# Filling matmuls counted per batch, and engine orders whose rounds differ, in an eight-core decoder kernel

## What was changed

The front's four strings of digits are replaced: each still gives every lane the same number of stages, but single stages stand at other places, and the eight rounds are no longer copies of one another. In the own part the strings of PE, ACT and DVE are new, and the number of filling matmuls in front of a stage is now given per batch (a digit for each of the core's four batches: round 0 lanes 0 and 1, then round 1 lanes 0 and 1). `fill` takes the round and the lane for that, and more stages have a count: the own part's 196 fillings in front of stages become 154; the 6 ahead of the first stage stay. All computing instructions stay the same. The strings of pool, act and dve are left out below, as are the other calls of `fill`, all of the same form.

```diff
 ORDER = {
...
     "pe": (
-        "0011000010110211023001130110012011302201313201323100131222020310231301122013233020321031231003212130"
-        "1320123023023302301212021332132212033200320310231130321102300113011001201130220131320132310013122202"
-        "0310231301122013233020321031231003212130132012302302330230121202133213221203320032031023113032110230"
-        "0113011001201130220131320132310013122202031023130112201323302032103123100321213013201230230233023012"
-        "1202133213221203320032031023113032110230011301100120113022013132013231001312220203102313011220132330"
-        "2032103123100321213013201230230233023012120213321322120332003203102311303211023001130110012011302201"
-        "3132013231001312220203102313011220132330203210312310032121301320123023023302301212021332132212033200"
-        "3203102311303211023001130110012011302201313201323100131222020310231301122013233020321031231003212130"
-        "1320123023023302301212021332132212033200320310231130321102300113011001201130220131320132310013122202"
-        "0310231301122013233020321031231003212130132012302302330230121202133213221203320032031023113032110230"
-        "0113011001201130220131320132310013122202031023130112201323302032103123100321213013201230230233023121"
-        "22332132223323232333"
+        "0101000310012101102003110110012011302210313201323100211322023012031320112013233200312031321320210331"
+        "2010230230123302101322021332132210233020302310321310231102013013101002101103221033120132310112203202"
+        "3010013321212013230302321031231032013321102023023201330210321202133213221303200230312032131032110230"
+        "0113011001201103202131301233210023121202013210031213102332030232103123103221303101202302301230323101"
+        "2201233123221302320030231032131032110203011301100120113021203312012031321032102320103213120120132330"
+        "0232031213013220113012312030223030323102210213321322120330023203103213102311020301130110021011301202"
+        "3312013320120213120203132013101201233230203120313212032011330120232031203302310122021332132212033020"
+        "3023103213103211032001130110012011322010313120332012013213220102130203112013323002132031321320130312"
+        "0120230232031032310122021332132212023300320310321310321102300113011020101103212031032132310012123202"
+        "3010321203112013233020312031231032103120132102302203303123012202331231221023300232031032131023110203"
+        "0113011001201103210231302133210210321202031031232110201332320032103123100321233101202320231032103312"
+        "23233212232332323323"
     ),
...
-                    keep_warm(b[u], fill(stage))
+                    keep_warm(b[u], fill(stage, it, s))
...
             "pe": (
-                "0000000100001000100100101000100100010100101000110101001010110101100101010001011010100110100110110110"
-                "1100101010100101010010001010011001010101011010011010011110101010011101010011010110010101111111101011"
-                "111111111111"
+                "0100100110100000100001000100100100001001001001010001001010101101000101101010101010001101010110110101"
+                "0010101100101101010010100111000101101000010010110010101101101011001111111001111101111110110110101011"
+                "111110101011"
             ),
...
-        CFILL = {"lna": 2, "lnav": 2, "conv": 5, "alpha": 3, "X0": 1, "W0": 2, "W1": 3, "W3": 2, "W4": 2, "S": 1,
-                 "norm1": 4, "lngv": 2, "yS0": 2, "yOT": 2, "lny": 3, "lnyv": 3, "lnf": 4}
-        fill = lambda stage: CFILL.get(stage, 0)
+        CFILL = {"lna": "3420", "lnav": "2424", "conv": "2242", "alpha": "3000", "M": "1001", "T0": "0003", "W0": "0101",
+                 "X1": "1000", "W1": "0231", "W2": "2001", "W3": "0002", "X4": "1002", "A": "1000", "W5": "0212",
+                 "S": "0101", "Oi": "0230", "norm1": "2003", "bc": "0203", "lngv": "1212", "yq": "1113", "yOT": "1014",
+                 "yAT": "0432", "lny": "1153", "lnyv": "0152", "fc": "1133", "pj": "0212", "lnf": "1132", "lnfv": "3331"}
+        def fill(stage, it, s):
+
+            return int(CFILL.get(stage, "0" * OWN)[it * LANES + s])
+
...
-                        keep_warm(b[2], fill("conv"))
+                        keep_warm(b[2], fill("conv", it, s))
...
```

More of the change, by code:

```diff
@@ L120 @@
     "pool": (
-        "0011000111223322332300110123232300011010011122233322332300110123232300011010011122233322332300110123"
-        "2323000110100111222333223323001101232323000110100111222333223323001101232323000110100111222333223323"
-        "0011012323230001101001112223332233230011012323230001101001112223332233230011012323230123"
+        "0101032001131222332301010123223300011010011122323322332300111022332300011010011122233322332301001123"
+        "2323000110100111223323223323001011232332000110100111223233223323001011223323000111000111223323223323"
@@ L124 @@
+        "0010112323320001110001112232332223330011102323320001101001112233232233230100112232330123"
     ),
     "pe": (
-        "0011000010110211023001130110012011302201313201323100131222020310231301122013233020321031231003212130"
-        "1320123023023302301212021332132212033200320310231130321102300113011001201130220131320132310013122202"
-        "0310231301122013233020321031231003212130132012302302330230121202133213221203320032031023113032110230"
-        "0113011001201130220131320132310013122202031023130112201323302032103123100321213013201230230233023012"
@@ L138 @@
+        "0120230232031032310122021332132212023300320310321310321102300113011020101103212031032132310012123202"
+        "3010321203112013233020312031231032103120132102302203303123012202331231221023300232031032131023110203"
+        "0113011001201103210231302133210210321202031031232110201332320032103123100321233101202320231032103312"
+        "23233212232332323323"
     ),
     "act": (
-        "0010101001112002321130300121103221330100122100313210120213332001312003212310312230320230310221013302"
@@ L141 @@
[L141 to L145, removed]
@@ L146 @@
-        "2001312003212310312230320230310221013302122101330203123231132002321130300121103221330100122100313210"
-        "1202133320013120032123103122303202303102210133021221013302031232311320023211303001211032213301001221"
-        "0031321012021333200131200321231031223032023310221332122332323233"
+        "0010110003111020221130300121130223130102012103301120210123330201312232013031022130302201330221013320"
+        "1221031302031232311032021321030301211032231301010221300311202102133032013123201321030212303022033012"
@@ new lines @@
+        "2101330212210133002312321312030232113030012110322133010012210013311102022333200131232020131301223030"
+        "2233010122013302122101320303123231132002321130300121130221330010212310301212010213330203112320021130"
+        "3122303022303102201133021221013300231232311320023211303002111302231300120121303012100112233320013122"
+        "0320311302123030223301022011330122210133002321323110320322113030012113021233010021321013012021012333"
+        "0201312320123103022130320203310220113301222101303203213213132002321130302011103221330100212130301010"
@@ L149 @@
+        "2211233320013123020213103122302302330102203131021221013302031232131320023211303001211032231301020121"
+        "0303112201021333200131230202311302123023203312233012223133223323"
     ),
     "dve": (
-        "0010101011200321130210313202001311200211330021123030112322330220313220313202033112012303120113200321"
-        "1302103132020013112002113300211230301123223302203132203132020331120123031201132003211302103132020013"
-        "1120021133002112303011232233022031322031320203311201230312011320032113021031320200131120021133002112"
@@ L154 @@
[L154 to L157, removed]
+        "0011001011200231130210312302010311202130130021132030121223330220313223013202103312012303102112003231"
@@ new lines @@
+        "1302013123020103112020131300211230301122323302203132231320012033120123031201120303211302013123020103"
+        "1120211033002113230102122333022031322103320201331201230312011203032113021031220300131120201133002112"
+        "3030112223330220331223130210230312013203120311200321130120312203010311202011330021312003112322330220"
+        "3132213032023103120123031203112003211302103123023100112200131300211320301212323302203130223130221303"
+        "2101230310231120023113010231320200131122001313002112303011232233021203322303120213031201230310211203"
@@ L158 @@
+        "032113021031230200131122103013002131200311232233022033122313220331232323"
     ),
@@ L491, in pe_attention @@
             if stage == t + "OT":
-                keep_warm(b[1], fill(stage))
+                keep_warm(b[1], fill(stage, it, s))
                 pe.wait_ge(ph.act[s], ph.AC.upto(it, t + "O"))
@@ L497, in pe_attention @@
             if stage == t + "AT":
-                keep_warm(b[2], fill(stage))
+                keep_warm(b[2], fill(stage, it, s))
                 pe.wait_ge(ph.dve[s], ph.DV.upto(it, t + "out"))
@@ L1159, in decoder @@
             "pe": (
```

(40 more changed lines are left out.)

## The program it belongs to

```python
x = _layernorm(x + _L0_attn_ref(x, ...))      # min-GRU scan, 16-head window attention, gated feed-forward
x = _layernorm(x + _L0_xattn_ref(x, ctx_768, ...))   # 16-head cross attention
x = _layernorm(x + _L0_ffn_ref(x, ...))       # linear layers quantised by the maximum over the whole tensor
x = _layernorm(x + _L1_attn_ref(x, ...))      # gated delta rule: state S, chunks of 64, 16 heads
x = _layernorm(x + _L1_xattn_ref(x, ctx_768, ...))   # 16-head cross attention
x = _layernorm(x + _L1_ffn_ref(x, ...))       # relu squared, spiking steps
```

```python
def quant_act_uint8(x):
    s = jax.lax.stop_gradient(jnp.maximum(jnp.max(x), EPS)) / 255.0
    q = jnp.clip(jnp.round(x / s), 0.0, 255.0) * s
```

## The kernel as it stood

| what | value |
|---|---|
| runs | 1006.55, 1007.31, 1121.06 us |
| the profiled execution, its own time | 1006.99 us |
| its span (core 0, the slowest) | 1005.2 us; the cores lie between 1000.7 and 1005.2 |
| mean granted TensorE clock of the cores | 0.98 to 0.984 of full speed |
| PE (TensorE matmul) busy | 924.0 us (92%), 10514 matmuls |
| DVE (VectorE) busy | 682.0 us (68%) |
| ACT (ScalarE) busy | 595.2 us (59%) |
| POOL (GpSimd) busy | 211.2 us (21%) |
| filling matmuls (line L333) | 202, 61.4 us busy |

### One profiled run, no edit

One profiled execution on the slowest core, in us unless ns is written; L12 is line 12 of the kernel. 1 busy time (PEld: TensorE's weight loads), 2 busy tenths in 40 slices (PEclk: granted clock), 3 DMA queues, 4 the chain that ended last, 5 costly groups with the idle time before them and its releaser, 6 DMA issues. The chain is left out here.

```text
span 1005.2 us, 24997 instructions; the slowest of 8 cores (1000.7 to 1005.2 us)
## 1 busy us (share of the span) xinstructions
PE 924.0 (92%) x10514; PEld 649.3 (65%) x10514; DVE 682.0 (68%) x1353; ACT 595.2 (59%) x1461; POOL 211.2 (21%) x454
## 2 busy tenths in 40 slices
PE   4999899999999999999999999997588998989987
PEld 3677577666767767766676776774245756566563
DVE  1687888779778777777977877776846444546433
ACT  3556766676675676667667567664644534545332
POOL 3311431240231233134124123311002020020200
PEclk9999999999999999999999999999869999999998
DMA  4600000000000000000000000000000000000000
GB/s 96 204 11 12 2 4 12 9 4 12 10 1 6 14 5 4 13 8 5 12 8 2 8 15 2 2 1 3 4 1 3 3 6 6 4 5 3 3 2 6
DMA packets 21584, 13.30 MB, mean 13 GB/s; under 512 B 9440, under 2 KB 19744, under 8 KB 21472
## 3 DMA queue, kind: packets, MB, share of 16 engines
q1 hardware_dynamic: 21472, 11.70, 4.4%
HBM read 11.43 MB, written 0.26 MB: 12 GB/s over the span
## 5 line engine op out<-in xcount | busy, mean ns | idle before, releaser
L453 DVE TENSOR_REDUCE m_front<-banks 128x4 f32<-128x512 f32 x256 | 174.8, 683 | 37.8 <-PE banks L384 26.7
L455 DVE TENSOR_TENSOR zels_front<-banks,m_front 128x512 f32<-128x512 f32 x256 | 177.1, 692 | 8.8
L433 ACT ACTIVATE PT_front<-banks 128x512 f32<-128x512 f32 x256 | 146.9, 594 | 54.7 <-PE banks L397 53.5
L397 PE MATMUL banks<-ident,zels_front 128*128 128x128 f32 x1024 | 155.3, 280 | 9.1 <-DVE zels_front L455 8.2
L397 PEld LDWEIGHTS banks<-ident,zels_front 128*128 128x128 f32 x1024 | 114.1, 141 | 56.3 <-DVE zels_front L455 35.9
L384 PE MATMUL banks<-Kbd_front,qT_front 32*128 32x512 f32 x512 | 135.6, 645 | 4.2 <-ACT PT_front L433 3.4
L618 ACT ACTIVATE rstd_front<-banks,eps 128x128 f32<-128x128 f32 x160 | 58.8, 367 | 48.3 <-PE banks L782 22.4
L406 PE MATMUL banks<-PT_front,V_front 128*32 128x128 f32 x2048 | 72.4, 277 | 2.1 <-ACT PT_front L433 1.8
L1198 POOL TENSOR_TENSOR PT<-zels,unit 128x512 f32<-128x512 f32 x20 | 25.5, 1276 | 225.9 <-ACT zels L1572 189.0
L446 DVE TENSOR_TENSOR Kbd_front<-banks,headmask 128x512 f32<-128x512 f32 x64 | 44.1, 689 | 40.7 <-PE banks L356 40.0
L333 PE MATMUL banks<-w_q,ident_bf 128*128 128x512 bf16 x202 | 61.4, 405 | 4.5 <-issue 2.3
(11 more groups left out here) (315 smaller groups left out, 1876.7 us busy)
## 6 DMA issues: line engine op xcount, KB each, us to landing
x_front<-in_xT_dram SPq DMA_DIRECT2D x32, 64.0 KB, 3.2
ctxT_front<-in_ctxT_dram SPq DMA_DIRECT2D x32, 48.0 KB, 1.8
mask_u_front<-in_key_mask_dram SPq DMA_DIRECT2D x32, 16.0 KB, 3.6
x_all<-in_w_r_dram SPq DMA_DIRECT2D x2, 256.0 KB, 10.3
w_q<-in_w_q_dram SPq DMA_DIRECT2D x1, 512.0 KB, 6.0
w_k<-in_w_k_dram SPq DMA_DIRECT2D x1, 512.0 KB, 7.2
w_v<-in_w_v_dram SPq DMA_DIRECT2D x1, 512.0 KB, 8.0
w_o_t<-in_w_o_t_dram SPq DMA_DIRECT2D x1, 512.0 KB, 8.4
```

The lines of the kernel that those rows point to most:

```text
L397: last = xp(n.bank[at % 2][:, j * P:(j + 1) * P], n.zels[:, at, j * P:(j + 1) * P], ident[:, :])
L433: act.activation(n.PT[:, unit_at(s, u), :], n.bank[u % 2][:, :], ACT.Exp, scale=-1.0).then_inc(ph.act[s], ph.AC.step(s, f"{t}PT{u}"))
L453: dve.tensor_reduce(top, scores, AX_X, ALU.min).then_inc(ph.dve[s], ph.DV.step(s, f"{t}max{u}"))
L455: dve.tensor_tensor(n.zels[:, u, :].rearrange("p (h k) -> p h k", h=HU), scores, top.unsqueeze(2).broadcast_to([P, HU, P]), ALU.subtract). ...
```

## Timing with the edit

Change in run time: -3.8%.

The changed kernel takes 970.92 us (median of 4 runs) against 1009.98 us for the kernel before beside it: a ratio of 0.9623, 95% interval 0.9572 to 0.9674, so 38 us less. Some executions were disturbed (one of four of each of these two kernels, 1023.62 and 1121.06 us, and two of six of the run with the fillings moved ahead, 1045.4 and 1081.06 us), and the ratios, and the 1003.94 us of that last run, leave them out. The forecast was 993 us, 979 to 1006.

A forecast was written before the change was run, and what follows sets the result against it. The prediction took TensorE to bound the kernel before and after the change. From 1007.3 us it took 6 us for the front and 8 us for the own part's fillings and order, giving 993 us, range 979 to 1006 us.

The forecast's parts named there:

- The front: Front: new strings can only win back part of the 37.74 us of TensorE idle; about 6 us taken as won.
- The sixth of the idle: Front: share of the 37.74 us TensorE idle taken as won, about 6 us, with some waits shortened and others lengthened.
- PE bounds the front: Front: TensorE bounds it, busy 662.26 of 700 us at clock 1.00, against VectorE 544.68 and ScalarE 464.99.
- The fillings: Own part: 42 of 196 filling matmuls removed, costing 8 us at most; 8 us taken for fillings and order together.
- the 0.19 us: Own part, chain that ended last: two fillings take 0.59 us, four take 0.97 us, so a further one costs 0.19 us.
- The order of the own part: Own part: new strings can close waits that the fillings hid; counted with the fillings in 8 us together.
- The clock: Own part: clock should hold; one full stretch below full speed, 950 to 975, granted 0.93, worth about 2 us either way.
- The way to a slower time: Front: moved stages meet data too late, idle grows by half, 19 us; own part gains only 4 us; 1022 us.

## Afterwards

### Why the prediction was right in direction and far too small

The own part alone, by runs (span less the start of its first matmul, median of the eight cores of the profiled execution, us). The score matmuls are the four 32-row matmuls of the last cross attention:

| strings of the own part | two fillings ahead of each score matmul | none there |
|---|---|---|
| old | 276.2 (kernel before) | 266.8 with the old counts, 269.5 with the new |
| new | 263.3 with the new counts | 248.7 with the old counts, 243.6 (changed kernel) |

- **The main cause.** The kernel became 38 us faster, 32.6 us of it in the own part. Two parts of the change act there, and each is worth more with the other. The fillings between the four 32-row score matmuls are gone: putting them back into the changed kernel lengthened the own part by 19.7 us. And the new strings run the core's two lanes beside each other from the start to the end: putting the old strings back lengthened it by 25.9 us. Taken one after the other from the kernel before, the score fillings give 9.4 us, the strings then 18.1 us and the other counts 5.1 us, together the 32.6 us; the front gives the other 4 to 5 us.
- **The front, said to win 6 us of its 37.7 us of PE idle: right, with some luck in the size.** With the front's strings alone the kernel took 1004.14 us against 1009.23 us, 5.3 us less by the ratio. On the cores shown PE's idle there fell by 4.0 us, to 33.7. The sixth of the idle that was taken as won rested on no row, so that it came out near is luck. That PE bounds the front also held: it was busy 662.26 of 700 us before and 660.00 of 693.7 us after.
- **The fillings, said to be 42 fewer at 0.19 us each, 8 us at most: this step failed.** It counted the net difference of fillings and did not ask where the ones removed had stood. 32 of them stood between score matmuls that use different quarters of the array's rows; all the other counts together went only from 164 to 154. There a pair of fillings cost not its own 0.53 us but also the overlap: the four score matmuls took 6.35 us with them and 1.14 us without. Put back into the changed kernel, 32 fillings cost 19.7 us, 0.62 us each. What ended the overlap was where they stood, not their number or length: in the kernel before, with the same number of fillings issued ahead of the four, the PE time of the score matmuls fell from 17.9 to 4.6 us all the same. With the old strings that move alone was worth 3.8 us of the own part (276.2 to 272.4), and taking the 32 away altogether another 5.6 us (to 266.8), 0.18 us each, near the 0.19 us that the prediction took for a filling. The Trainium skill, page "TensorEngine Tiling (Array Packing)", section "Tiling Modes", states that tiles of the array work in parallel and that "Changing tiling mode (not just tile) drains the TensorE". By that rule a full-height matmul between two 32-row ones ends their overlap; the traces agree, with 1.14 us for the four side by side and 6.35 us with fillings between them. The trace of before already showed it: one score matmul every 1.59 us in the chain, with a filling pair in front of each. The pair at 858.19 us, one of the two places from which the 0.19 us was worked out, is such a pair.
- **The order of the own part, said to be worth little and counted within the same 8 us: this step failed too.** The old strings started lane 1 24.5 us after lane 0 and left it alone for 23.1 us at the end; the new ones 4.8 and 4.1 us. With the old strings in an otherwise changed kernel the kernel took 999.06 us instead of 970.92. The traces of these two kernels show where that goes (medians of the eight cores): PE is idle for 40.6 us of the own part against 25.1, and the mean clock is 0.94 against 0.97, which is 16.2 against 7.3 us lost at full speed. Of the idle, 15.3 us against 7.4 lie before lane 1's first LayerNorm and after lane 0's last; the rest lies between, where both lanes run. So the distance of the lanes is one part of it and the order between is another, and no run changed that distance alone.
- **The clock, said to hold but for one stretch worth about 2 us: failed in part.** The prediction named 950 to 975 as the one full stretch of the own part below full speed and passed over its beginning, as it took the own part to begin near 750 and not at 727.4: there the first 20 us were granted 0.59 of the clock on the core shown (a mix of the two levels, 1.2 and 2.4 GHz), and 0.83 in the changed kernel. Over the whole own part the mean was 0.96 before and 0.97 after (medians of the eight cores; the core shown before had the lowest, 0.94). That is 11.0 and 7.3 us lost at full speed (the share of clock missing, times the length of the own part), so about 4 of the 32.6 us are the clock's.
- **Why the two parts need each other.** With the old strings, removing the score fillings brought 9.4 us and moving them ahead of the four brought 3.8 us, although PE was busy 17.7 and 13.8 us less (medians of the eight cores). The difference is mostly waiting: PE's idle grew from 28.5 to 36.7 and 38.4 us, while the mean clock fell from 0.96 to 0.945 in the first and stayed at 0.96 in the second. With the fillings removed, PE waited 5.1 to 6.4 us for VectorE before the next transposes, a wait that no core of the kernel before lists and that the changed kernel has at 0.4 us. With the new strings, removing the score fillings let the idle grow only from 23.7 to 25.1 us. The new strings have work of the other lane to put there: in the last batch the old string goes straight from the score matmuls to their four transposes, and the new one issues three stages of the other lane in between.
- **Counting per batch** was worth 3.7 us in time: with the old counts, one for all batches (and none at the score matmuls), in the changed kernel it took 974.62 us. With the old strings the new counts brought nothing: the own part took 269.5 us with them and 266.8 us without.
- **The way to a slower time**, a front whose idle grows by half, did not come about: the idle fell to 33.7 us.

### What to carry to other kernels

When instructions are taken away, look at what stood on either side of each: a filling inside a run of matmuls that share the array by row groups costs the overlap of the whole run, here 5.2 us for the eight fillings of a batch (6.35 less 1.14 us) whose own length is 2.1 us (four pairs of 0.53 us). Two lanes on one engine should start and end close together; stretches where one lane is alone at either end are a place to look for order gains. With the old strings in the changed kernel the 60 us of such stretches had 15.3 us of idle PE and a granted clock of 0.75 at the start and 0.86 at the end, while the stretch between had 0.98. Gains of this kind do not add: the PE time freed at the score fillings was worth nearly its full length with the new order (19.7 of 20.0 us) and about half of it with the old (9.4 of 17.7 us).

### What the runs showed of the hardware

Four 32-row float32 matmuls of 512 columns on different row groups took 1.14 us together and 1.12 us for one alone, so side by side they cost next to nothing more; two 128-row bf16 matmuls between them brought them to one every 1.59 us. Cores that run the same program in one execution ended up to 14 us apart: with the score fillings put back, the fastest took 982.3 us at a mean clock of 0.991 and the slowest 996.6 us at 0.977.
